# An adaLN transformer block on 8 cores: gate and up products in halves with a bank each, one plain fp32 projection, and a written-out order of stages

## The diff under test

- gate/up: a tile's 704 columns went in pieces of 256, 256 and 192, gate and up side by side in one bank; now they go in two halves of 352, and a half's gate and up have a bank each. ACT's tanh and the first DVE operation follow the gate, the second DVE operation follows the up.
- projection: the three products of split operands become one plain fp32 product; the stage y_split (ACT and DVE) and the split of w_proj go.
- h: ACT writes the whole h in fp32 (h_full) and copies its high part from there; DVE makes the low part in one operation instead of two, and the bank is given back after ACT's first operation.
- exp sums: all sums are kept and the check looks at them once at the end, instead of a running least and most in every y_recip.
- order: the scheduling model goes; the order of the stages on each engine is written out as a string of letters.

```diff
-    GUW = C
+    GUW = FF // 2
...
-            add("act", b, "y_split", ...)
-            add("dve", b, "y_split", ...)
...
+ORDER = {
+    "pe": (
+        "TTqqmjVrVossqssvsqTvsrTsvsvVssvsvsvrssqvssvsqsvvrwsswvsVsvsvsvwrsvssqwssvvssqssvsvsTssvwTwvwsvwr"
...
+    def run(self):
+        taken = {e: [] for e in ENGINES}
+        for engine in ENGINES:
+            queues = {name: iter(queue) for name, queue in self.queues[engine].items()}
+            taken[engine] = [next(queues[STAGES[engine][letter]]) for letter in ORDER[engine]]
...
             def h_T(n, cc, hf):                                  # ACT
+                nc.scalar.activation(h_full[:, cc, :], bank(n, "h_T", cc, hf), ACT.Identity,
+                                     bias=mod_cols[:, 0, cc, n % B:n % B + 1],
+                                     scale=mod_cols[:, 1, cc, n % B:n % B + 1]).then_inc(bank_read(n, "h_T", cc, hf), 1)
...
+                nc.scalar.activation(hT[0][:, cc, :], h_full[:, cc, :], ACT.Copy).then_inc(h_hi, 1)
...
             def h_T(n, cc, hf):                                  # DVE
-                nc.vector.scalar_tensor_tensor(out=h_full[:, :], in0=bank(n, "h_T", cc, hf),
-                                               scalar=mod_cols[:, 1, cc, n % B:n % B + 1],
-                                               in1=hT[0][:, cc, :].bitcast(F32), op0=ALU.mult, op1=ALU.subtract
-                                               ).then_inc(bank_read(n, "h_T", cc, hf), 1)
-                wait_bank(dve, read, n, ("h_T", cc, hf))
-                nc.vector.tensor_scalar(hT[1][:, cc, :], h_full[:, :], mod_cols[:, 0, cc, n % B:n % B + 1], None,
-                                        ALU.add).then_inc(h_lo, 1)
+                nc.vector.tensor_tensor(hT[1][:, cc, :], h_full[:, cc, :], hT[0][:, cc, :].bitcast(F32), ALU.subtract
+                                        ).then_inc(h_lo, 1)
...
             def y_recip_(n, g, sg):
-                done.add(nc.vector.reciprocal(y_recip[:, g % 2, some], sums))
-                done.add(nc.vector.tensor_tensor(sum_least[:, some], sum_least[:, some], sums, ALU.min))
-                done.add(nc.vector.tensor_tensor(sum_most[:, some], sum_most[:, some], sums, ALU.max))
+                nc.vector.reciprocal(y_recip[:, i % 4, 0:sum_cols(sg)], y_sums[:, i % (NSEG * NG), 0:sum_cols(sg)]
+                                     ).then_inc(recips, 1)
...
-            def gate_up(n, t, s):                                # DVE
+            def gate(n, t, s):
+                k = (n * NT + t) * NGU + s
+                dve.wait_ge(tanhed, k + 1)
+                silu = tanh_g[:, k % 2, :]
+                nc.vector.scalar_tensor_tensor(out=silu, in0=silu, scalar=1.0, in1=bank(n, "gate", t, s)[:, 0:GUW],
+                                               op0=ALU.add, op1=ALU.mult).then_inc(bank_read(n, "gate", t, s), 1)
...
+            def up(n, t, s):
...
+                nc.vector.tensor_tensor(hid[:, t % 2, GU_FIRST[s]:GU_FIRST[s] + GUW], tanh_g[:, k % 2, :],
+                                        bank(n, "up", t, s)[:, 0:GUW], ALU.mult).then_inc(bank_read(n, "up", t, s), 1)
...
             def proj(n, p):                                      # PE
-                pe.wait_ge(wproj_made, 2)
-                pe.wait_ge(y_lo, n * NPAIR + p + 1)
+                pe.wait_ge(loaded["wproj"], 16)
+                pe.wait_ge(y_scaled, y_unit(n, segment_of(n % B, p) + 1, 0) // 2 * 2)
                 wait_bank(pe, read, n, free=("proj", p))
                 for t in range(2):
-                    tok = slice(t * P, (t + 1) * P)
-                    last = products(bank(n, "proj", p)[:, t * C:(t + 1) * C], lambda i, k: wproj[i][:, k, :],
-                                    lambda i, k: yT[i][:, k, tok], CC, True)
+                    tok = slice((2 * p + t) * P, (2 * p + t + 1) * P)
+                    for ck in range(CC):
+                        last = nc.tensor.matmul(bank(n, "proj", p)[:, t * C:(t + 1) * C], y_all[:, ck, tok], wproj[:, ck, :],
+                                                start=(ck == 0), stop=(ck == CC - 1))
...
+            def products_of_tile(n, t, s, which):                # PE
+                tok = slice((t % 2) * P, (t % 2 + 1) * P)
+                first = (which == "up") * FF + GU_FIRST[s]
+                wait_bank(pe, read, n, free=(which, t, s))
+                products(bank(n, which, t, s)[:, 0:GUW], lambda j, k: wgu[j][:, k, first:first + GUW],
+                         lambda j, k: xqT[j][:, k, tok], CC, True).then_inc(bank_written(n, which, t, s), 1)
```

More of the change, by code:

```diff
@@ L44, with __init__, add @@
 class Order:
-    def __init__(self, banks, later, stay):
-        self.banks, self.later, self.stay = banks, later, stay
+    def __init__(self, banks):
+        self.banks = banks
         self.stages = {}
-        self.before = {}
-    def add(self, engine, b, name, unit, takes, urgency, after=(), lag=SIGNAL, bank_until=None):
+        self.queues = {e: {} for e in ENGINES}
+    def add(self, engine, b, name, unit, after=(), bank_until=None):
         key = (engine, b, name) + unit
[L57 to L61, removed]
+        self.stages[key] = (list(after), bank_until)
+        self.queues[engine].setdefault(name, []).append(key)
@@ L62, in add @@
         return key
     def run(self):
[L65 to L74, removed]
-            for engine in ENGINES:
[L76 to L143, removed]
@@ new lines, in run @@
+        taken = {e: [] for e in ENGINES}
+        for engine in ENGINES:
+            queues = {name: iter(queue) for name, queue in self.queues[engine].items()}
+            taken[engine] = [next(queues[STAGES[engine][letter]]) for letter in ORDER[engine]]
+            assert sorted(map(str, taken[engine])) == sorted(str(k) for k in self.stages if k[0] == engine), engine
+        done, holders, at = set(), [], dict.fromkeys(ENGINES, 0)
+        while len(done) < len(self.stages):
+            before = len(done)
+            for engine in ENGINES:
+                while at[engine] < len(taken[engine]):
+                    key = taken[engine][at[engine]]
+                    after, until = self.stages[key]
+                    held = [holders[-self.banks]] if until and len(holders) >= self.banks else []
+                    if any(k in self.stages and k not in done for k in after + held):
+                        break
+                    if until:
+                        holders.append(until)
+                    done.add(key)
+                    at[engine] += 1
+            assert len(done) > before, [taken[e][at[e]:at[e] + 1] for e in ENGINES]
@@ L145 @@
+        return {e: [(0.0, key[1], key[2], key[3:]) for key in taken[e]] for e in ENGINES}
 Laid = namedtuple("Laid", "H D CC NT NPAIR NH HT FFC FFP half_rows GUW GU_FIRST NGU HQ_CHUNKS GH NG NM M "
@@ L186, in last_segment @@
     def last_segment(b, hf=NH - 1):
-        return max(sg for sg, (b_, q, _) in enumerate(SEGMENTS) if (b_, q // HALF) == (b, hf))
+        return max((sg for sg, (b_, q, _) in enumerate(SEGMENTS) if (b_, q // HALF) == (b, hf)))
     def segment_of(b, p):
-        return next(sg for sg, (b_, q, many) in enumerate(SEGMENTS) if b_ == b and q <= 2 * p * P < q + many)
+        return next((sg for sg, (b_, q, many) in enumerate(SEGMENTS) if b_ == b and q <= 2 * p * P < q + many))
     STEPS = [(sg, g, kb) for sg in range(NSEG) for g in range(NG) for kb in range(last_block(sg) + 1)]
@@ L234, in qk_before @@
         return (i // (NH * CC), i % CC, i // CC % NH) if i >= 0 else None
-    order = Order(NBANKS, tuning["LATER"], tuning["STAY"])
+    order = Order(NBANKS)
     add = order.add
@@ new lines, in front @@
+        add('pool', b, 'ln1_stats', (hf,), [('dve', b, 'ln1_stats', hf)] + know(last_front('act', 'ln1', b, hf)))
+        add('act', b, 'ln1', (hf,), [('pool', b, 'ln1_stats', hf)])
+        ago = [('pe', b_, 'qk', u, ten, h_) for b_, h_ in [halves_ago(b, hf)] for u, ten in qk_units()]
+        ago += [('pe', b_, 'v', h_ * 2 + i) for b_, h_ in [halves_ago(b, hf)] for i in range(2)]
+        for cc in range(CC):
+            add('pe', b, 'h_T', (cc, hf), [('act', b, 'ln1', hf)] + know(*ago), bank_until=('act', b, 'h_T', cc, hf))
+            add('act', b, 'h_T', (cc, hf), [('pe', b, 'h_T', cc, hf), ('dve', 0, 'mod_cols')] + know(*ago,
+                last_h_T('dve', cc, b, hf)))
+            add('dve', b, 'h_T', (cc, hf), [('act', b, 'h_T', cc, hf)])
@@ L287, in front @@
-            add("dve", b, "qk", (u, ten, hf), 0.65, urgency, [("act", b, "qk", u, ten, hf)])
+            add('pe', b, 'qk', (u, ten, hf), [('dve', b, 'h_T', cc, hf) for cc in range(CC)] + [('dve', 0,
+                'split_attn')] + know(*(('sp', b_, 'stack', g, ten, h_) for g in (2 * u_, 2 * u_ + 1))),
+                bank_until=('dve', b, 'qk', u, ten, hf))
+            add('act', b, 'qk', (u, ten, hf), [('pe', b, 'qk', u, ten, hf)] + know(*(('sp', b_, 'stack', g, ten,
+                h_) for g in (2 * u_, 2 * u_ + 1))))
```

(161 more changed lines are left out.)

317 lines of the change are left out of this document (132 added, 185 removed), and 16 rows, old and new, of the table STAGES.

## The computation

```python
h = layernorm(x) * (1 + ca) + sa
q, k, v = split(h @ w_attn + b_attn, 3)                 # 16 heads of 16
y = softmax(causal(q @ k.T / 4)) @ v
x = x + ga * (y @ w_proj + b_proj)
h = layernorm(x) * (1 + cb) + sb
xq = fp4_quant_dequant(h)                               # blocks of 16 channels
hid = silu(xq @ wq_gate.T) * (xq @ wq_up.T)             # 704 wide
x = x + gb * (fp4_quant_dequant(hid) @ wq_down.T)
```

## The kernel as it stood

| what | before |
|---|---|
| time, median of 3 runs | 415.23 us (413.99 to 418.08) |
| the profiled execution: its own time / its span | 415.52 us / 413.6 us |
| busy PE (matmul) / PEld (weight load) | 353.1 us (85%) / 244.2 us (59%) |
| busy DVE / ACT / POOL | 298.8 / 255.9 / 209.7 us |
| spans of the 8 cores | 407.3 to 413.6 us |
| mean granted TensorE clock of the 8 cores | 0.925 to 0.955 |

### One profiled run, no edit

One profiled execution on the slowest core, in us unless ns is written; L12 is line 12 of the kernel. 1 busy time (PEld: TensorE's weight loads), 2 busy tenths in 40 slices (PEclk: granted clock), 3 DMA queues, 4 the chain that ended last, 5 costly groups with the idle time before them and its releaser, 6 DMA issues. The chain is left out here.

```text
span 413.6 us, 8415 instructions; the slowest of 8 cores (407.3 to 413.6 us)
## 1 busy us (share of the span) xinstructions
PE 353.1 (85%) x2835; PEld 244.2 (59%) x2835; DVE 298.8 (72%) x645; ACT 255.9 (62%) x406; POOL 209.7 (51%) x323
## 2 busy tenths in 40 slices
PE   0599698779989989999997999999999998967952
PEld 0587345325526455766764777686876577866952
DVE  3541286879853755778988688797997779998782
ACT  1534668799888879687665567768566783222310
POOL 8610344503232471848489665738657748352430
PEclk9996959899998999999995999999999998966968
DMA  7946453545234130333262102001020001000001
GB/s 169 289 102 158 111 134 68 131 90 122 46 79 115 53 83 9 72 71 81 52 168 66 48 11 58 9 9 39 24 58 20 2 10 36 25 0 27 1 27 34
DMA packets 27576, 27.99 MB, mean 68 GB/s; under 512 B 8678, under 2 KB 19588, under 8 KB 27524
## 3 DMA queue, kind: packets, MB, share of 16 engines
q1 hardware_dynamic: 27524, 27.36, 27.1%
HBM read 10.30 MB, written 2.11 MB: 30 GB/s over the span
## 5 line engine op out<-in xcount | busy, mean ns | idle before, releaser
L1266 ACT ACTIVATE prob<-psS 128x1024 f32<-128x1024 f32 (+2 forms) x160 | 145.2, 944 | 39.2 <-PE psY L1828 24.3
L1091 POOL TENSOR_SCALAR_AFFINE_SELECT prob<-prob 128x128 f32<-128x128 f32 (+1 forms) x176 | 70.9, 430 | 101.0 <-ACT prob L1266 100.4
L1828 PE MATMUL psY<-prob,v_ones 128*17 128x256 f32 (+1 forms) x960 | 85.6, 448 | 9.6 <-POOL prob L1091 8.9
L1765 PE MATMUL psW<-wgu,xqT 128*128 128x256 f32 (+1 forms) x576 | 78.8, 292 | 5.4 <-DVE arena L1594 4.3
L1765 PEld LDWEIGHTS psW<-wgu,xqT 128*128 128x128 f32 x576 | 72.7, 200 | 16.4 <-issue 10.9
L1808 PE MATMUL psS<-qst,kst 64*128 64x256 f32 (+1 forms) x480 | 68.5, 370 | 9.3 <-ACT prob L1266 8.5
L1808 PEld LDWEIGHTS psS<-qst,kst 64*128 64x128 f32 x480 | 38.1, 195 | 51.0 <-ACT prob L1266 29.0
L1765 PE MATMUL psW<-wdown,hqT 128*128 128x256 f32 x272 | 40.2, 308 | 3.0 <-DVE hqT L1616 1.5
L1765 PEld LDWEIGHTS psW<-wdown,hqT 128*128 128x128 f32 x272 | 37.7, 214 | 6.9 <-DVE hqT L1612 3.5
L1828 PEld LDWEIGHTS psY<-prob,v_ones 128*17 128x17 f32 x960 | 18.6, 96 | 33.6 <-POOL prob L1091 11.3
L1312 ACT ACTIVATE arena<-psW 128x256 f32<-128x256 f32 (+1 forms) x48 | 17.8, 371 | 31.3 <-PE psW L1765 30.2
(11 more groups left out here) (151 smaller groups left out, 510.3 us busy)
## 6 DMA issues: line engine op xcount, KB each, us to landing
kst<-parts_k SPq DMA_DIRECT2D x48, 128.0 KB, 2.4
qst<-parts_q SPq DMA_DIRECT2D x48, 128.0 KB, 2.6
x_norm<-x SPq DMA_DIRECT2D x4, 512.0 KB, 5.5
x_res<-x SPq DMA_DIRECT2D x8, 256.0 KB, 2.9
out<-x_res SPq DMA_DIRECT2D x8, 256.0 KB, 2.3
y_all<-y_raw SPq DMA_DIRECT2D x48, 32.0 KB
prob<-w_mod SPq DMA_DIRECT2D x1, 1024.0 KB, 13.2
rows<-mod_dram SPq DMA_DIRECT2D x4, 256.0 KB, 4.0
```

Of the source, the lines that this page charges most:

```text
L1091: ins = nc.gpsimd.affine_select(out=tile, in_=tile, compare_op=ALU.is_ge, fill=0.0, base=0, pattern=[[0, places], [1, P]], channel_multipl ...
L1266: nc.scalar.activation(weights(n, sg, g, kb, r), score_banks(n, sg, g, kb, r), ACT.Exp, scale=D ** -0.5).then_inc(exped, 1)
L1765: last = nc.tensor.matmul(out_ap, *((a, w) if weight_moves else (w, a)), start=(i == 0), stop=(i == len(todo) - 1))
L1828: last = nc.tensor.matmul(psY[j * M:j * M + D + 1, off:off + w], v_ones[:, kb, g * GH + j, :], weights(n, sg, g, kb, r)[:, t, i * w:(i + 1 ...
```

## Timing with the edit

Change in run time: -3.6%.

The changed kernel took 400.92 us (median of 4 runs, 400.23 to 402.23) against 416.2 us for the kernel before in the same comparison: a ratio of 0.9641 with a 95% interval of 0.9606 to 0.9676. The profiled execution took 402.23 us, with a span of 400.2 us on its slowest core.

A forecast was written before the change was run, and what follows sets the result against it. TensorE was taken to bound the kernel until the last attention step, then the chain through the last pair and tiles. 415.2 less 13 (gate/up) and 3 (VectorE in the tail) gave 399, stated as 400 us, range 390 to 411.

The forecast's parts named there:

- TensorE sets the pace until the last attention step: Whole kernel up to the tail: TensorE is the limit, busy for 38.90 of 40 us from 240 to 280 us.
- Gate/up takes 13 us less, at 175 ns for a 352-wide matmul: Gate/up on TensorE: 384 matmuls at 175 ns, 67 us instead of 80.1, nearly all of the saving on the path.
- The projection is a draw: Projection on TensorE: 32 plain fp32 matmuls at an estimated 400 ns each replace 96 cheap ones (13.2 us), no gain or loss.
- VectorE loses some 20 us, worth 3 in the tail: VectorE: some 20 of 299 us go; only shorter waits in the middle, about 3 us on the tail's chain.
- The new order at nothing: Order of the stages on the engines: priced at no gain or loss.
- The way to a slower kernel: banks held by two stages per half: Gate/up halves hold two of three banks; 0.6 us more wait in each of 32, slower clock: about 421 us; slower chance 0.07.

## Looking back

### Why the prediction came out

The forecast was 400 us and the time 400.92. But its terms for gate/up and the projection were off and the order was missing from it; that the errors made up for each other was luck.

The main cause of the gain is that the lighter work and an order that suits it came together: with all the new operations in the order of before the kernel took 427.75 us (433.26 with the halves placed otherwise), with the new order and nearly the old work 423.95, and with both 400.92, against 416.2 before. The 26.8 us between the first and the third are TensorE's: 17.3 us less idle time and 9.4 us less busy time at a higher granted clock, for the same 2,611 matmuls.

Where the order acts and where the operations do shows in how far TensorE had come (us, medians of the 8 cores of one execution each). When half of the 960 attention products have begun, all these kernels have begun the same tile work: gate/up of four tiles, the down products of two, the projection of four pairs.

| kernel | half of the attention products begun | from there to the last one | from the last one to the end |
|---|---|---|---|
| before | 220.8 | 119.2 | 71.1 |
| order of before; plain projection, h and exp sums new | 225.5 | 119.7 | 71.0 |
| order of before; all operations new | 225.4 | 122.6 | 73.7 |
| the same, halves placed otherwise | 230.0 | 121.5 | 75.6 |
| new order; three pieces and split projection put back | 215.9 | 135.4 | 67.3 |
| new order; three pieces put back | 211.4 | 130.2 | 63.8 |
| new order; split projection put back | 213.5 | 124.7 | 66.6 |
| the change | 209.4 | 123.7 | 62.8 |

The first and the last column go mainly by the order: every kernel with the new one is ahead of the kernel before in both, whatever its gate/up and projection are, and none with the old order is by more than 0.1 us. The last column is shorter because the new order leaves 102 down products behind the last attention product where the old one leaves 119. The stretch between, which has that tile more in the new order, goes by the operations there: 135.4 us with the old gate/up and projection, 130.2 with the old gate/up alone, 123.7 with the new ones. So the order wins 5 to 11 us in the first half, and the new operations keep them from being lost again.

- *TensorE sets the pace until the last attention step.* Right for the full stretch: it is busy for 39.02 of 40 us between 240 and 280 us, 38.90 before. But the forecast read only that stretch; the lead was won in one that was not full, 40 to 160 us, where TensorE's busy time rose from 103.91 to 110.54 us of 120.
- *Gate/up takes 13 us less, at 175 ns for a 352-wide matmul.* The step that failed: the group shows 75.5/384 = 197 ns, and 4.6 us less in all. The rate is to be read at one clock. At full clock, a piece of 12 matmuls of 256 columns starts 1.56 us ahead of what follows it (130 ns each), one of 192 columns 1.52 us (127 ns); after, 12 of 352 in a row do in 2.03 us (169 ns), and the 6 of a gate or an up that stands alone in 1.12 us (187 ns). So 352 columns cost about in proportion to 256 (179 ns), and only the 192-wide third was overpaid. A tile costs 2 x 1.56 + 1.52 = 4.64 us before and 4.06 to 4.48 after, 3 to 9 us for 16 tiles, of which the group shows 4.6. The forecast had set 141 ns, a mean over both clocks, against 175. Still, with the three pieces put back alone the kernel took 410.02 us, 9 more; 1.7 of it is busy time of TensorE and 7.2 its idle time. That the waits come from three rounds of TensorE, ACT and VectorE per tile instead of two is argued, not shown: VectorE waits 15.5 us for tanh in that run and 6.0 after.
- *The projection is a draw.* Wrong twice. On TensorE it costs 2.7 us more (15.9/32 = 497 ns for a plain fp32 matmul; the estimate was 400, which no row gave). For the kernel, it is worth about 10 us in the new order: with the split alone put back it took 411.39 us. Between y_norm and the last projection lie 3.1 us instead of 0.1, ahead of four projections TensorE stands still for 7.1 us in all instead of 0.4, and its total busy time is the same, 345.9 and 346.1. The forecast counted engine time where the length of a chain was at stake.
- *VectorE loses some 20 us, worth 3 in the tail.* The amount was right (18.5); what it is worth was not. The tail did become shorter, but by the order: with less work on VectorE in the order of before it stayed at 71.0 us, and that kernel took 421.76 us, 6 more than before.
- *The new order at nothing.* The missing term. Taken back alone it costs 27 us or more. It cannot be priced by itself either, since the new order with nearly the old work loses 2%.
- *The way to a slower kernel: banks held by two stages per half.* It did not come. TensorE waits 5.96 us once, in the tail, with a slow stretch behind it (17 down products in 3.83 us instead of 2.24), but a wait of 3.27 us stands at the same place before, and one of 4.91 with the three pieces put back, when gate and up share one bank. In the change ACT's tanh is through at 348.71 us, but VectorE starts on that gate only at 352.50, because the operations of the last projection, of a layer norm, of the exp sums' check and of a quantisation stand ahead of it in its queue.

What stays open: the orders in the experiments were completed by hand, with no search. How far the old work would come with an order laid anew for it, and how far the new work without its best order, was not tried; nor was another place for the part of VectorE in the split projection, which stood behind h_scale. All kernels with the new order have the new h and exp sums too. So the experiments show that order and operations only pay together here, not how the 15 us are to be shared out, nor which of the moves in the order wins the first half; there the scores' waits for exp fell from 7.3 us to 0.2.

### What to carry to other kernels

In a kernel whose queues are laid down ahead of time, an operation's worth is its worth in one order. Taking work away without laying the order anew can cost time (6 and 12 us here), and an experiment that puts one part back measures the part and the misfit together, so read TensorE's idle and busy time apart: they tell whether work or waiting came back. Compare the kernels at a point where the same work is done, as half of the attention products here: that tells which part a change acts on. And price a stage that sits between two others by the time from the end of the one to the start of the next, not by its busy time alone.

### What the runs showed of the hardware

- At full clock, fp32r matmuls with 128x128 weights cost 127 ns for 192 columns, 130 for 256 and 169 to 187 for 352, each with its own weight load. The Trainium skill, in "TensorE: Matmul & The Clock Gate", section "Back-to-back issue gap", says that the spacing in a stream of weight loads and matmuls is set by both; that 64 columns less save only 3 ns here is in line with it.
- A plain fp32 matmul of 256 columns costs 497 ns of TensorE and shows as two records of 379 ns each; the three split products that it replaces cost 13.2/32 = 412 ns, 137 each. The Trainium skill, in "FP8 and Floating Point Precision", section "TensorE Precision Notes", counts four passes for true FP32; the trace has 497/137 = 3.6 times one fp32r product, near to it.
- The same matmuls differ by 9.4 us of busy time between two orders, with mean granted clocks of 0.952 and 0.923. In the tail after, behind a gap of 5.96 us, the granted clock is 0.50 from 358.1 to 361.6 us (the level of 1.2 GHz) and 17 down products take 3.83 us; at full clock 17 take 2.24. So a gap was paid twice here, as idle time and again in what ran behind it.
